# Routing reads ahead of the softmax normalisation, and two rows per partition in the expert stages

## The edit

In attention, VectorE's two reads of `a_psM` for routing move up: `route_shift` (logits, w = 0) and `route_read` (counts, w = 2) now come behind both `read_scores` of the step and ahead of its second `invert`, which normalises four heads. In both expert stages a chunk's rows lie on the partitions as pairs, rows 2p and 2p + 1 on partition p, so that a load or store moves 2 KB in one piece per partition; for the second expert stage's gathers the index grids are built to match. In the first expert stage SyncE issues the row loads as well, four chunks ahead, and the order of its issues is written anew: row load for chunk c + 4 when chunk c has been transposed, then the store of chunk c - 2, then the weights of the expert that reuses its place.

```diff
--- before.py
+++ after.py
@@ -913,10 +913,13 @@
                 if w == 2 and routed(g, 1):
                     route_norm(plus(g, -1), 1 - par)
                 read_scores(g, 2 * w + 1)
+                if w == 0 and routed(g, 2):
+                    route_shift(plus(g, -2))
+                if w == 2 and routed(g, 2):
+                    route_read(plus(g, -2))
                 invert(g, 2 * w + 1)
                 if w == 0:
                     if routed(g, 2):
-                        route_shift(plus(g, -2))
                         route_best(plus(g, -2))
                 if w == 1:
                     if proj:
@@ -929,7 +932,6 @@
                     update_x(g, w)
                 if w == 2:
                     if routed(g, 2):
-                        route_read(plus(g, -2))
                         route_slots(plus(g, -2), par)
                     if not first and prep:
                         add_rows(plus(g, 2), 1)
@@ -1235,23 +1237,41 @@
                 sp.dma_start(w_in[:, e], w1.rearrange("(c p) n -> p c n", p=P)).then_inc(s_w[e], 16)
                 sp.dma_start(w_out[:, e], w2.rearrange("(c p) n -> p c n", p=P)).then_inc(s_w[e], 16)
 
-            def body(it, last):
+            def load_rows(it, c):
+                r0 = it * (CB * TOK) + c * TOK
+                sp.dma_start(rows[:, c % RB], buf[bass.ds(r0, TOK) if not isinstance(it, int) else slice(r0, r0 + TOK)]
+                             .rearrange("(p i) n -> p i n", p=P)).then_inc(s_r[c % RB], 16)
+
+            def store(it, c):
+                r0 = it * (CB * TOK) + c * TOK
+                sp.wait_ge(s_ye, it * CB + c + 1)
+                sp.dma_start(yd[bass.ds(r0, TOK) if not isinstance(it, int) else slice(r0, r0 + TOK)]
+                             .rearrange("(p i) n -> p i n", p=P), y[:, c % 2]).then_inc(s_st[c % 2], 16)
+
+            def body(it, fresh, last):
                 for c in range(CB):
-                    r0 = it * (CB * TOK) + c * TOK
-                    sp.wait_ge(s_ye, it * CB + c + 1)
-                    sp.dma_start(yd[bass.ds(r0, TOK) if not last else slice(r0, r0 + TOK)]
-                                 .rearrange("(i p) n -> p i n", p=P), y[:, c % 2]).then_inc(s_st[c % 2], 16)
-                    if c % NC == NC - 1 and not last:
-
-                        weights(it + 1, c // NC)
-
+                    if not last:
+                        sp.wait_ge(s_tx, it * CB + c + 1)
+                        load_rows(it + 1, c)
+                    if not fresh or c >= 2:
+                        store(*((it, c - 2) if c >= 2 else (it - 1, CB + c - 2)))
+                        if not last:
+                            weights(it + 1 if c >= 2 else it, (c - 2) % CB)
+                        elif c < 2:
+                            weights(it, (c - 2) % CB)
+
+            load_rows(0, 0)
             weights(0, 0)
-            sp.wait_ge(s_tx, 1)
+            for c in range(1, RB):
+                load_rows(0, c)
             for e in range(1, EB):
                 weights(0, e)
-            with sp.Fori(0, NIT - 1) as it:
-                body(it, False)
-            body(NIT - 1, True)
+            body(0, True, False)
+            with sp.Fori(1, NIT - 1) as it:
+                body(it, False, False)
+            body(NIT - 1, False, True)
+            for c in range(CB - 2, CB):
+                store(NIT - 1, c)
             for i in range(2):
                 sp.wait_ge(s_st[i], NCH // 2 * 16)
 
@@ -1360,21 +1380,6 @@
                         out(it, c - 1, fresh and c <= 2)
             each(ve, body)
             out(NIT, -1, False)
-
-        @block.gpsimd
-        def _(pool):
-            g_ = nc.gpsimd
-
-            def body(it, fresh):
-                for c in range(CB):
-                    if not (fresh and c < RB):
-                        pool.wait_ge(s_tx, (c if fresh else it * CB + c) - RB + 1)
-                    r0 = c * TOK if fresh else it * (CB * TOK) + c * TOK
-                    pool.sem_inc(t.s_passed, 1)
-                    g_.dma_start(rows[:, c % RB], buf[bass.ds(r0, TOK) if not fresh else slice(r0, r0 + TOK)]
-                                 .rearrange("(i p) n -> p i n", p=P)).then_inc(s_r[c % RB], 16)
-
-            each(pool, body)
 
 
 def experts1(nc, t, d):
@@ -1724,9 +1729,9 @@
                                               in_offset=bass.IndirectOffsetOnAxis(ap=cur[:, b, i:i + 1], axis=0)
                                               ).then_inc(s_r[b], 16)
 
-            g_.iota(local[:], pattern=[[0, E], [P, NT]], base=0, channel_multiplier=1,
+            g_.iota(local[:], pattern=[[0, E], [TOK, NC], [1, GT]], base=0, channel_multiplier=GT,
                     allow_small_or_imprecise_dtypes=True).then_inc(s_grid, 1)
-            g_.iota(glob[:], pattern=[[CAP, E], [P, NT]], base=0, channel_multiplier=1,
+            g_.iota(glob[:], pattern=[[CAP, E], [TOK, NC], [1, GT]], base=0, channel_multiplier=GT,
                     allow_small_or_imprecise_dtypes=True).then_inc(s_grid, 1)
             pool.wait_ge(s_src, 1)
             each(pool, body)
```

## The program it belongs to

```python
def reference(...):
    x = x + tanh(g_xattn[0]) * _L0_xattn_ref(_layernorm(x), ctx, bias, ...)   # 16 heads of 64
    x = x + tanh(g_ffn[0]) * _L0_ffn_ref(_layernorm(x), router_w, w1, w2)
    x = x + tanh(g_xattn[1]) * _L1_xattn_ref(_layernorm(x), ctx, ...)
    x = x + tanh(g_ffn[1]) * _L1_ffn_ref(_layernorm(x), Wg, W_in, W_out)
    return x                                     # x: 32 x 128 x 256, f32

# attention, layer 0
    scores = jnp.einsum('bhqd,bhkd->bhqk', q, k) * atten_scale
    scores = scores + bias[None, None, :, :] * head_scale[None, :, None, None]
    attn = jax.nn.softmax(scores, axis=-1)
    out = jnp.einsum('bhqk,bhkd->bqhd', attn, v).reshape(...)
    return out @ W_out + b_out
# attention, layer 1: layernorm of both inputs, clip(attn, -11, 11), softmax, the same products

# experts, layer 0: E = 64, K = 4, I = 128, CAP = 256
    logits = x @ router_w
    probs_all = jax.nn.softmax(logits, axis=-1)
    top_p, top_i = jax.lax.top_k(probs_all, K)
    ...
    buf = jnp.zeros((E, CAP, h), dtype=x.dtype).at[expert_id, pos].set(perm_x)
    h1 = jnp.einsum('ech,ehf->ecf', buf, w1)
    g = jax.nn.silu(h1[..., :I]) * h1[..., I:]
    y = jnp.einsum('eci,eih->ech', g, w2)
    perm_y = y[expert_id, pos]
    out = jnp.zeros((T, h), dtype=x.dtype).at[token_idx].add(perm_y * perm_probs[:, None])
# experts, layer 1: E = 8, K = 2, F = 512, capacity 1280, gelu(a) * g, gates renormalised
```

## Where the time went without the edit

| what | value |
|---|---|
| median of the timed runs | 2169.0 us |
| profiled execution, its own time | 2167.65 us |
| its span | 2166.0 us |
| PE, DVE, ACT, POOL busy | 86%, 61%, 46%, 29% |
| attention 0, stretch 200 to 650 us | PE busy 430.35 of 450 us, DVE 340.63, DMA share 0.09 |
| attention 1, stretch 1040 to 1600 us | PE busy 526.43 of 560 us, DVE 431.88, DMA share 0.14 |
| experts 0, stretch 880 to 920 us | PE busy 38.67 of 40 us, DMA share 0.92, 279 GB/s |
| experts 1, stretch 1700 to 2020 us | PE busy 313.56 of 320 us, DMA share 0.30 |

### Profiler output for the unedited kernel

The page is one execution under the profiler, slowest core; times in us unless marked ns, Lnnn a source line. Parts: engine busy times, 40 slices in busy tenths (PEclk is TensorE's granted clock), DMA queues, the critical chain, the costliest instruction groups (busy, mean ns, idle before and its releaser), DMA issues. The chain is left out here.

```text
span 2166.0 us, 44028 instructions
## 1 busy us (share of the span) xinstructions
PE 1858.5 (86%) x14851; PEld 1673.9 (77%) x14851; DVE 1315.6 (61%) x3630; ACT 1002.8 (46%) x2467; POOL 637.1 (29%) x776
## 2 busy tenths in 40 slices
PE   5999999999996499967999999999996499999920
PEld 5888888888885388856987888888885499999920
DVE  3677777777777233336777777777876344444433
ACT  3767676676664123224554444445452233333300
POOL 0012232222232422223334343334421422222046
PEclk9999999999998699988999999999998699999965
DMA  6676010011000499971111111111100422222134
GB/s 213 242 259 224 26 40 33 24 36 36 24 27 22 155 274 279 279 226 44 36 39 45 45 49 34 44 44 49 41 25 20 146 89 88 88 87 88 35 102 145
DMA packets 131037, 205.95 MB, mean 95 GB/s; under 512 B 15856, under 2 KB 90129, under 8 KB 130896
## 3 DMA queue, kind: packets, MB, share of 16 engines
q1 hardware_dynamic: 103504, 128.36, 17.3%
q0 software_dynamic: 27392, 75.84, 11.9%
HBM read 111.56 MB, written 94.37 MB: 95 GB/s over the span
## 5 line engine op out<-in xcount | busy, mean ns | idle before, releaser
L469 POOL DMA_INDIRECT buf<-a_rxn,a_disp x192 | 197.1, 1027 | 258.0 <-DVE comb L853 108.4
L1112 PE MATMUL a_psM<-a_wo,a_oT 128*128 128x256 f32 x1024 | 232.7, 380 | 2.5 <-ACT a_oT L621 1.4
L600 ACT ACTIVATE a_S<-a_S,a_mn 128x128 f32<-128x128 f32 x512 | 198.7, 394 | 52.5 <-DVE a_mn L889 52.5
L1112 PEld LDWEIGHTS a_psM<-a_wo,a_oT 128*128 128x128 f32 x1024 | 191.6, 190 | 31.0 <-ACT a_plain L545 2.0
L79 PE MATMUL e_psH<-e_x_hi,e_w_hi 128*128 128x256 f32 x640 | 185.1, 289 | 0.0
L869 DVE TENSOR_TENSOR a_S<-a_S,a_rz 128x512 f32<-128x512 f32 x256 | 177.3, 693 | 8.8
L81 PE MATMUL e_psH<-e_x_hi,e_w_lo 128*128 128x256 f32 x640 | 181.9, 284 | 0.0
L80 PE MATMUL e_psH<-e_x_lo,e_w_hi 128*128 128x256 f32 x640 | 181.8, 284 | 0.0
L79 PE MATMUL a_psP<-a_c_hi,a_wk_hi 128*128 128x256 f32 x512 | 155.0, 303 | 9.2 <-DVE a_c_lo L746 9.2
L79 PE MATMUL a_psP<-a_x_hi,a_wq_hi 128*128 128x256 f32 x512 | 157.6, 308 | 5.2 <-DVE a_x_lo L746 5.2
L1064 PE MATMUL a_psS<-a_kT,a_qT 64*128 64x128 f32 x2048 | 151.5, 288 | 2.1 <-ACT a_qT L585 1.6
(11 more groups left out here) (185 smaller groups left out, 4946.2 us busy)
## 6 DMA issues: line engine op xcount, KB each, us to landing
y<-e_y SPq DMA_DIRECT2D x104, 256.0 KB, 2.7
buf<-a_zeros SPq DMA_DIRECT2D x16, 1280.0 KB
buf<-a_zeros SPq DMA_DIRECT2D x16, 1024.0 KB, 6.0
e_w_in<-in_L_ffn_w SPq DMA_DIRECT2D x64, 256.0 KB, 4.1
e_rows<-buf POOLq DMA_DIRECT2D x64, 256.0 KB, 4.5
a_ctx<-in_ctx SPq DMA_DIRECT2D x32, 256.0 KB, 2.7
e_w_out<-in_L_ffn_w SPq DMA_DIRECT2D x64, 128.0 KB, 4.5
e_w<-in_L_ffn_W_in SPq DMA_DIRECT2D x8, 1024.0 KB, 6.2
```

What stands on the lines that cost most here:

```text
L469: g_.indirect_dma_start(out=buf, out_offset=bass.IndirectOffsetOnAxis(ap=disp[:, par, i, k:k + 1], axis=0), in_=rxn[:, par, i], in_offset= ...
L600: ins = a.activation(s[:, h], s[:, h], ACT.Exp, bias=mn[:, u % 2, h:h + 1], scale=-1.0, accum_out=z[:, u % 2, h:h + 1])
L1112: ins = mm(psM[:, 0], oT[:, c], wo[:, c], start=c == 0, stop=c == HP - 1)
```

## Forecast, written ahead of the run

TensorE was taken to bound all three stages the change touches; gains of 12 + 10 + 8 + 1 = 31 us gave a predicted 2138 us, range 2115 to 2154.

## Timing with the edit

The edit saved 1.7% of the run time.

The changed kernel took 2134.42 us (median of 4 runs, 2133.76 to 2135.22) beside 2170.1 us for the kernel before (median of 4): the ratio is 0.9834, with a 95% interval of 0.9817 to 0.9851.

A forecast was written before the change was run, and what follows sets the result against it.

The forecast's parts named there:

- First attention layer, forecast 12 us: First attention layer: the counts' read overtakes a 0.81 us normalisation in 15 groups; TensorE keeps the gain, 12 us.
- Second attention layer, logits, forecast 10 us: Second attention layer: the whole 0.78 us wait for the logits vanishes in each of 13 groups, 10 us.
- Second attention layer, counts, forecast 0: Second attention layer: counts read 1.5 us earlier, but VectorE stays busy and TensorE waits for the normalisation instead; 0 counted.
- First expert stage, forecast 8 us from half the descriptors: First expert stage: half the descriptors for rows and stores close most gaps before hidden products; 8 of 10 us counted.
- Start of that stage, forecast 1 us: Start of the first expert stage: 1 us gained, counted beside the 8 us for the gaps.
- The forecast's way to end slower: First expert stage: row loads behind weights and stores come late, 45 us lost against 22 gained, 2192 us; slower 0.04.
- Second expert stage, forecast 0: Second expert stage: bound by products, so the change gains 0 there.

## Review

### Why the prediction was right in its time, and where a step of it failed

**The main cause.** The change made the kernel 35.7 us faster (2134.42 us against 2170.1) because TensorE, which bounds attention and the first expert stage, waits less; its busy time fell by only 4.2 us. In attention its next transposes wait until VectorE has read the routing counts or logits out of the one PSUM buffer that they share, and these reads now come earlier; in the expert stage it waits for weights and rows, and these land sooner. Three parts of the change give it. The early read of the routing counts alone makes the kernel take 2153.47 us beside 2169.55, the early read of the logits alone 2160.71 us, and moving the first expert stage's row loads from GpSimd to SyncE alone 2157.5 us: 16.1 + 8.8 + 12.1 = 37 us. The pair layout alone, which the title names, brings nothing: 2172.03 us, a ratio of 1.0009 (0.9999 to 1.0019).

**First attention layer, forecast 12 us: right.** The forecast took the part of a normalisation that the read overtakes, 0.81 us, times 15 groups. TensorE's wait for the counts fell by 0.81 us per group (19.6 to 10.7 us over 11 groups), and with the counts read early alone the first expert stage began 12.9 us sooner. VectorE had idle time later in each group (2.28 us in one stop, in which it waited for TensorE), so next to nothing was given back.

**Second attention layer, logits, forecast 10 us: right.** With this read early alone the layer was 9.6 us shorter, and the 8.6 us of waits for the logits between 1040 and 1600 us were gone, against 2.0 us more for the counts.

**Second attention layer, counts, forecast 0: nearly right.** The read comes a whole normalisation sooner (1.53 us), and with this read early alone TensorE's wait for the counts fell from 19.9 to 1.5 us; but the layer lost only 2.9 us, no more than what an untouched stage moves by; with both reads early it lost 11.8 and 14.5 us in two kernels, 2.2 and 4.9 more than with the logits' read alone. TensorE goes on to wait for normalised scores (3.9 us before, 11.8 after) and for the context (5.0 us, new). VectorE goes on with one break of 1.1 us to its next long stop (2.65 us before, 2.61 after), and from the normalisation of the router's rows to the end of that stop it took 20.96 us before and 20.79 in the changed kernel: putting one instruction ahead of another does not make a full chain shorter.

**First expert stage, forecast 8 us from half the descriptors: the size held, the cause was wrong.** This is the step that failed. The forecast priced TensorE's gaps ahead of the hidden products at 10 us for the stage, counted 8 of them, and gave that gain to the 2 KB pieces. The gaps did close, from 8.5 us over the stage to 0.8, but not by the pieces: the pair layout alone left the stage at 217.0 us of 218.0, with 8.1 us of TensorE's idle time ahead of the hidden products. The row loads on SyncE's queue with 1 KB pieces brought it to 209.7 us, and on ScalarE's queue to 204.0 us. That the size held is luck, since the change also moved the queue.

Two readings speak against the pieces. GpSimd's queue moves the rows in packets of 3.3 KB with either layout, so these packets were never halved; and ScalarE's row loads, in packets of 0.96 KB, made the stage shorter still. With the loads on SyncE's queue, pairs are worth 0.4 to 2.2 us (207.5 and 209.3 us beside 209.7), within what stages vary by.

What costs is GpSimd's software queue beside the others. In the stretch 760 to 920 us of the kernel before, its row loads held 33.0% of the DMA engines' time for 12.62 MB, which is 0.330 x 160 / 12.62 = 4.2 us per MB, while SyncE's transfers took 0.588 x 160 / 31.87 = 3.0; ScalarE's row loads took 0.317 x 160 / 13.37 = 3.8 us per MB. That is 9% less for the same rows, and the weights landed sooner too, 3.5 and 3.6 us after their issue in place of 4.1 and 4.5. GpSimd's instruction for a row load fell from 711 to 546 ns with the pair layout, and the stage stayed, so the time in which GpSimd issues is an unlikely reason. Whether the rest of the cost is the making of descriptors, their reading, or the way the queues take turns was not tried.

The forecast read the gaps as waits for weights and rows. By its rows 3.5 of the 7.5 us ended with weights and 3.1 with ScalarE's copy of the transposes.

**Start of that stage, forecast 1 us: not kept.** TensorE's wait for the first rows fell from 23.2 to 21.5 us, but the second chunk's rows, now issued by SyncE behind the first weights, cost a wait of 1.5 us that was not there before.

The forecast's way to end slower, late rows for each expert because loads stand behind weights and stores in one queue, did not happen otherwise: in the changed kernel the rows landed 3.9 us after their issue on SyncE's queue, and before 4.6 on GpSimd's, and they are needed only three experts later.

The Trainium skill, "DMA: Bandwidth & Descriptors", section "Issuing engine by pattern", names SyncE for a simple load or store and GpSimd for indirect ones; its section "SWDGE vs HWDGE vs iDMA" says that GpSimd writes its descriptors into rings in SBUF, while SyncE and ScalarE have hardware for it. The trace agrees with that choice of engine: the same row loads issued by SyncE or ScalarE shorten the stage by 8.3 and 14.0 us. That the rings are the reason no run here shows. The same page, section "Why small descriptors are slow (HBM only)", puts the overhead of a packet at about 3 cycles beside 32 B per cycle; as an estimate from that page, two packets of 1 KB take 70 cycles and one of 2 KB takes 67, so pairs would save 4% of such a transfer. The 1.0 us measured for the layout alone agrees in that it is small; the cycles themselves no run here shows.

**Second expert stage, forecast 0: missed by 3.7 us.** It took 379.1 us in place of 375.4. With this stage alone put back in the changed kernel it took 374.5 us, and the kernel 2131.73; with the layout alone added to the old kernel it took 378.2. The stage is bound by products, but its first two chunks wait for gathers, and the second chunk's came later: TensorE waited 8.14 us for it in place of 3.85. The index grids took 0.70 and 0.68 us in place of 0.38 and 0.37, and GpSimd's instructions for that chunk's two gathers 1.73 and 1.93 us in place of 0.98 and 1.11. The rest of the wait is landing: the second of these instructions ended 1.90 us after SyncE had begun to issue the next expert's weights, in place of 0.41 us, and its rows were used 6.20 us after its end in place of 3.41. The forecast looked only at the steady part. Why the two instructions take longer stays open; the old layout has such instructions too, for in every kernel the 25th, 35th and each tenth gather up to the 75th took 1.56 to 1.89 us.

**The sum.** The forecast was 31 us less. Between the two profiled runs it was 32.8 us: 14.5 up to the first expert stage (forecast 12 and 1), 10.5 in that stage (8), 11.8 in the second attention layer (10), less 3.7 in the second expert stage and 0.3 in the combination (0). By the medians it was 35.7 us. So gains that were somewhat larger than forecast hid the loss that was not forecast, and 8 of the 31 us came by another way than the one they were counted for; to that extent the hit is luck.

### What to carry to other kernels

Where one PSUM buffer serves several users, put its reads ahead of work that nobody waits for soon: the gain is at most the length of the work that the read overtakes, and at most the wait. Count it only where the reading engine has idle time behind, since on a chain that is full to its next stop the wait only moves on. When a change moves a transfer to another engine and also changes the size of its pieces, test the two apart before naming a cause; here the queue alone gave 8.3 to 14.0 us in its stage and the size of the pieces 1.0 us, which is within what a stage moves by. And look at the first chunks of a stage as well as at its steady part.

### What the runs showed that was not expected

Row loads of plain, contiguous rows from GpSimd's queue slow the other transfers and TensorE with them: 218.0 us for the stage, against 209.7 with SyncE's and 204.0 with ScalarE's hardware queue beside SyncE's. By one profile of each, two hardware queues next to each other made the stage 5.7 us shorter than one in which loads, stores and weights stand in order, although the DMA engines' share of SyncE alone was already 94.3%. By the medians the two kernels are nearer, 15.1 and 12.1 us below the kernel before, and the order of SyncE's issues differs between them too, so the number of queues is not shown to be the reason.

An index grid with one more dimension, of the same 80 numbers per partition, took GpSimd 0.70 us in place of 0.38.
